# A routed expert layer in half tiles: ScalarE's weight copy two passes ahead, ring positions loaded in front of the waits

## The edit

On ScalarE the copy for the second half is made for the pass two ahead rather than one ahead, and stands behind the output rows of the pass before instead of in front of them; two copies come ahead of the loop. On ScalarE and VectorE the load of the ring's position stands at the head of the step, in front of the waits. TensorE's, GpSimd's and SyncE's programs are as before, and so are the buffers.

```diff
-                def copy_dn(i, p):
-                    both = dve.value_load(M.tile_info[0:1, bass.ds(number(i, p), 1)], min_val=0, max_val=top)
+                def ring_of_second(i, p):
+                    return dve.value_load(M.tile_info[0:1, bass.ds(number(i, p), 1)], min_val=0, max_val=top)
+
+                def copy_dn(i, p, both):
...
                 def step(i, p):
+                    both = ring_of_second(i, p)
                     dve.wait_ge(sem["silu_done"], number(i, p) + 1)
...
-                    copy_dn(i, p)
+                    copy_dn(i, p, both)
...
-                def copy_gu(i, p):
-                    both = act.value_load(M.tile_info[0:1, bass.ds(number(i, p), 1)], min_val=0, max_val=top)
+                def ring_of_second(i, p):
+                    return act.value_load(M.tile_info[0:1, bass.ds(number(i, p), 1)], min_val=0, max_val=top)
+
+                def copy_gu(i, p, both):
                     at = (both >> (NEXT_AT + RING_AT)) & (WRING - 1)
                     if later(i, 1):
                         act.wait_ge(sem["gu_psum"], number(i, p) - 1)
...
                 def step(i, p):
+                    if after(i, p, 2):
+                        both = ring_of_second(*after(i, p, 2))
                     act.wait_ge(sem["gu_psum"], number(i, p) + 1)
                     if later(i, 1):
                         act.wait_ge(sem["h_rows"], number(i, p) - 1)
                     nc.scalar.activation(silu[:, p, :], ps[:, 2 + p, 0:INNER], ACT.Silu).then_inc(sem["silu_done"], 1)
-                    if after(i, p, 1):
-                        copy_gu(*after(i, p, 1))
                     if after(i, p, -1):
                         out_rows(*after(i, p, -1))
-                copy_gu(0, 0)
+                    if after(i, p, 2):
+                        copy_gu(*after(i, p, 2), both)
+                copy_gu(0, 0, ring_of_second(0, 0))
+                copy_gu(0, 1, ring_of_second(0, 1))
                 steps(act, step)
```

## What the kernel has to compute

```python
# x: 2048 tokens x 512; 32 experts, inner width 192
shared = silu(x @ ws_gate) * (x @ ws_up) @ ws_down
topw, topi = top_k(softmax(x @ router_w), 4);  topw = topw / topw.sum(-1)
combine = zeros(2048, 32).at[token, topi].add(topw)
g = einsum('th,ehi->eti', x, w_gate);  u = einsum('th,ehi->eti', x, w_up)
routed = einsum('eti,te,eih->th', silu(g) * u, combine, w_down)
out = layernorm(x + shared + routed)
```

## Baseline

| | us |
|---|---|
| median of three runs | 2847.3 (2843.72 to 2849.22) |
| the profiled execution, its own time | 2848.94 |
| its span in the trace | 2847.4 |
| TensorE busy in the span | 2472.4 (87%) |
| ScalarE busy | 775.2 (27%) |
| VectorE busy | 1225.8 (43%) |
| the window 2400 to 2500: TensorE busy, ScalarE busy | 90.53, 39.18 |
| `own_gu` copies: first start, last start | 2249.5, 2714.9 |

### Its profile

One profiled execution on the slowest core, in us unless ns is written; L12 is line 12 of the kernel. 1 busy time (PEld: TensorE's weight loads), 2 busy tenths in 40 slices (PEclk: granted clock), 3 DMA queues, 4 the chain that ended last, 5 costly groups with the idle time before them and its releaser, 6 DMA issues. The chain is left out here.

```text
span 2847.4 us, 33150 instructions
## 1 busy us (share of the span) xinstructions
PE 2472.4 (87%) x10401; PEld 1037.7 (36%) x10402; DVE 1225.8 (43%) x1824; ACT 775.2 (27%) x1356; POOL 825.8 (29%) x844
## 2 busy tenths in 40 slices
PE   4469989989989768998998999796999799998987
PEld 1033343343444324334433433332444333333332
DVE  3846647647530236435533633421410133333347
ACT  1021131121121233263153335222000133333432
POOL 3716417327210222231221322110170022222245
PEclk7579989999989979798989989668999899999988
DMA  6401132031140100001000100004250246554446
GB/s 237 137 0 48 31 103 67 28 118 56 49 148 1 55 15 19 16 1 49 15 1 1 49 1 1 30 1 174 91 207 4 81 159 196 191 174 164 155 123 191
DMA packets 122553, 226.81 MB, mean 80 GB/s; under 512 B 11504, under 2 KB 55664, under 8 KB 122448
## 3 DMA queue, kind: packets, MB, share of 16 engines
q1 hardware_dynamic: 99408, 149.90, 16.2%
q0 software_dynamic: 23040, 75.52, 7.9%
HBM read 295.24 MB, written 79.82 MB: 132 GB/s over the span
## 5 line engine op out<-in xcount | busy, mean ns | idle before, releaser
L385 POOL TENSOR_TENSOR large<-xpT,dbc 128x512 f32<-128x512 f32 x224 | 291.7, 1331 | 88.3 <-DMA dbc<-delta_rows 64.8
L428 DVE TENSOR_TENSOR_SCAN large<-ps,large 128x512 f32<-128x512 f32 x256 | 290.9, 1196 | 38.2 <-POOL large L385 38.1
L2084 PE MATMUL ps_expert<-w_gu,rowsT 128*64 x640 | 226.9, 498 | 49.0 <-ACT own_gu L2185 47.1
L2087 PE MATMUL ps_expert<-own_gu,rowsT 128*64 128x384 f32 x640 | 227.3, 499 | 0.0
L913 PE MATMUL ps<-large,x_inT 128*128 128x512 f32 x384 | 197.2, 641 | 11.0 <-SPq L1577 10.1
L1148 DVE TENSOR_TENSOR sq<-sq 128x2048 f32<-128x2048 f32 (+1 forms) x64 | 95.5, 1492 | 227.1 <-POOL sq L1103 227.1
L2212 POOL DMA_DIRECT2D expert_out<-y_exp x80 | 52.4, 655 | 365.8 <-ACT y_exp L2176 358.2
L1478 DVE TENSOR_REDUCE most<-ps 128x2 f32<-128x256 f32 (+3 forms) x128 | 103.5, 823 | 126.5 <-PE ps L1260 126.2
L268 PE MATMUL ps<-large,ones_at 128*32 128x512 f32 x512 | 82.1, 718 | 87.3 <-DVE large L428 87.3
L2108 PE MATMUL ps_expert<-w_dn,hT_exp 96*64 x320 | 152.3, 598 | 2.1 <-issue 2.1
L2111 PE MATMUL ps_expert<-own_dn,hT_exp 96*64 96x512 f32 x320 | 152.3, 598 | 0.0
(11 more groups left out here) (291 smaller groups left out, 4140.7 us busy)
## 6 DMA issues: line engine op xcount, KB each, us to landing
w_gu<-in_w_gu SPq DMA_DIRECT2D x160, 768.0 KB
w_dn<-in_w_dn SPq DMA_DIRECT2D x160, 384.0 KB
expert_rows<-zeros SPq DMA_DIRECT2D x4, 5120.0 KB, 23.0
rows<-expert_rows POOLq DMA_DIRECT2D x80, 256.0 KB, 3.2
expert_out<-y_exp POOLq DMA_DIRECT2D x80, 256.0 KB, 2.5
dbc<-delta_rows SPq DMA_DIRECT2D x64, 256.0 KB, 3.2
x<-x SPq DMA_DIRECT2D x12, 1024.0 KB, 4.6
x_inT<-in_xT SPq DMA_DIRECT2D x4, 1024.0 KB, 6.7
```

Of the source, the lines that this page charges most:

```text
L385: nc.gpsimd.tensor_tensor(A.u[:, i % RING, :], A.xpT[:, c, :], A.dbc[:, s % DRING, :], ALU.mult).then_inc(sem["product"], 1)
L428: nc.vector.tensor_tensor_scan(A.h[:, i % HRING, :], decay_ps[:, c, s:s + 1].to_broadcast([P, S]), A.u[:, i % RING, :], 0.0, ALU.mult, ALU ...
L2084: nc.tensor.matmul(ps[0:PART, 2 + p, 0:2 * INNER], rowsT[:, p, k, 0:PART], w_gu[:, bass.ds(at, 1), k, :].rearrange("p a n -> p (a n)"), st ...
L2087: last = nc.tensor.matmul(ps[PART:P, 2 + p, 0:2 * INNER], rowsT[:, p, k, PART:P], own_gu[:, p, k, :], start=(k == 0), stop=(k == KC - 1), ...
```

## Measured

Faster: a run takes 0.86% less time than it did.

The kernel with the change takes 2819.93 us (median of four runs, 2819.27 to 2820.57), the kernel before, beside it, 2846.73 us. The ratio is 0.9914, with a 95% interval of 0.9899 to 0.9929: 27 us, or 0.9%, faster. The profiled execution took 2819.27 us, its span is 2817.7 us.

The account below looks back on a forecast made before the run. The prediction took TensorE to bound the expert block, with its regular gap before the gate and up products. It summed 2847.3 - 35 (gap closed) + 6 (earlier need for weights) to about 2818 us, range 2804 to 2839.

Parts of the forecast that it names:

- The gain is at most 47.1 us: TensorE's gap before the gate and up products, put down to ScalarE's copy into own_gu: closing it gains at most 47.1 us.
- A quarter of the gap, 12 us, stays because TensorE loads a ring position of its own: Before the gate and up products, TensorE's own load, hidden behind the copy, keeps a quarter; 35 us come back.
- The earlier need for the weights costs 6 us, since SiLU has slack before `h` is turned: On ScalarE, a new expert, at most 32 times, can hold up the copy and SiLU; estimated cost 6 us.
- VectorE's moved load is off the path: VectorE's moved ring-position load is off the path from SiLU to the next pass's products; no size given.

## Afterwards

### Why the time came out as predicted, and where two terms of the sum were wrong

The prediction was 2818 us, and the time was 2819.93 us. The main cause is the one it named: ScalarE's copy of the second half's weights, with the load of its ring position in front, ended after TensorE was ready for it, in every pass. That the number is only 2 us off is partly luck, as the steps below show. These are TensorE's gate and up products and its down products in the trace before, from the block's first SiLU to its last (busy, mean ns | idle before, releasers):

```profile
L2084 PE MATMUL ps_expert<-w_gu,rowsT 128*64 x632 | 222.0, 495 | 42.7 <-ACT own_gu L2185 40.7 <-issue 1.2 <-DMA w_gu<-in_w_gu 0.8
L2111 PE MATMUL ps_expert<-own_dn,hT_exp 96*64 96x512 f32 x313 | 147.4, 592 | 0.0
```

TensorE lost 42.7 us before the gate and up products; after the change a regular pass has no gap there and lasts 5.26 us, against a median of 5.80. With the loads alone moved the kernel took 2795.44 us, with the copy's lead alone 2822.97 us: either half takes the copy off the path.

Step by step:

- *The gain is at most 47.1 us.* The size came out, but the reading behind it was too large: the 47.1 us count the 6.4 us before the block's first products, which stayed, so the gaps that could close were 42.7 us. Two kernels came near 47: the one with the loads alone moved, and the changed kernel with SyncE issuing the weights two passes earlier (2795.26 us). Both are 46 to 47 us below the 2841.83 us that the kernel before took beside them. In their traces TensorE's busy time in the block fell as well, from 420.4 to 414.2 and 413.6 us; why is not shown.
- *A quarter of the gap, 12 us, stays because TensorE loads a ring position of its own.* This term was wrong as a steady cost: in a regular pass that load is hidden, and the gap is zero. It is laid open only where `h` comes late, 15 times, mostly at about 0.9 us: in these passes VectorE had `h` done 0.06 to 0.96 us before TensorE turned it, in the others 0.9 to 1.4 us. That the 15 gaps add up to 12.1 us, as the 12 us had it, is luck. Put in front of the turning of `h`, the load left 2.4 us of the 12.1, and the kernel took 2807.91 us, 9 us (by the ratios) to 12 us (by the medians) less than the changed one; this includes the clock, below.
- *The earlier need for the weights costs 6 us, since SiLU has slack before `h` is turned.* This was the term that was mis-sized most. Copied two passes ahead, the weights of a new expert were wanted 3.6 us before they landed in one late pass of the trace (7.7 us from issue to copy), and SiLU stands behind the copy in ScalarE's order. It came 2.1 us late, more than the 1.2 to 1.4 us by which `h` is early in a regular pass. 18 passes grew beyond 5.5 us. With the weights issued two passes earlier (and two more passes written out at either end of the loop), the time fell by 22 us (ratios) to 25 us (medians). That is what the earlier need costs, with the laid-open register load and the lower clock that follow from it. The late weights by themselves are about 13 us of it, twice the 6: so far the kernel with TensorE's load put in front (2807.91 us) is from this one (2795.26 us).

So 47 - 12 - 6 = 29 us was forecast, and about 46 - 24 = 22 us came from the expert block by these kernels, 20.8 us in the two traces (its first SiLU to its last went from 463.3 to 442.5 us). The two wrong terms, 18 us together against 22 to 25, are one mechanism, late weights that lay the register load open, and together they were too small. The rest of the 27 us, inside the interval of 20 to 29 us that the ratio leaves, is not in the block. The profiled execution reached the block's first copy at 2243.5 us instead of 2249.5 and took 124.0 us instead of 127.8 behind the block's last SiLU; but in the traces of the six kernels, one execution each and the same program outside the block, that start lies anywhere from 2243.5 to 2250.0 us and that end from 123.9 to 127.8. So it reads as scatter and no gain, and that it filled up the forecast is luck.

*VectorE's moved load is off the path*: the lead alone, with both loads in their old places, could not be told apart from the whole change, and before the down products, which read VectorE's copy, TensorE never stood idle in the trace before (0.0 us above). The moved load was not tried by itself.

### What to carry to other kernels

Where an engine waits, then reads a register from memory for the work behind the wait, put the read in front: here that alone, on ScalarE and VectorE, gave 46 us, more than the longer lead did. Working further ahead also moves the need for the inputs forward; the transfers' issue has to move by as much, or the gain goes to new waits, as 22 to 25 us of 47 did here. A gap that the profile puts down to a copy or a transfer that was long done is worth a look at the waiting engine's own register loads.

### What the runs showed of the hardware

A late `h` can cost more than its wait. In the late pass TensorE was busy 1.59 of 3.30 us, and in the 3.2 us that followed its granted clock was 0.51 instead of 1.00: 0.64 us from one pair of products to the next instead of 0.32. 29 of the 640 pairs took 0.48 us or more in the changed kernel, 12 before the change (all in the block's first two passes), 5 or 6 in three of the experiments and 16 with the lead alone; the 17 more than before are about 5 us, an estimate (17 x 0.3). In the changed kernel all but those of the block's first pass stand in four passes, where TensorE waited 0.78 to 1.92 us for `h` and then another 0.87 to 0.96 us for its register load. With that load put in front of the turning of `h`, waits for `h` of up to 1.13 us stayed, the gaps behind them were 0.24 us at most, and no pair outside the first pass ran slowly: here it took both waits. The Trainium skill, in "TensorE: Matmul & The Clock Gate", the part on the HAM clock gate, has two levels, 1.2 and 2.4 GHz, set by how busy the engine was of late; the 0.51 and 1.00 of this trace agree.

A load of a ring position took 0.30 us on TensorE's queue and 0.28 on ScalarE's (medians), but it delayed the work behind it by more, mostly 0.7 us from SiLU to the copy before the change and 0.9 us on TensorE in the late passes; register work follows each load in the traces. The Trainium skill, in "DMA: Bandwidth & Descriptors", its section on latency and other measured facts, gives a floor of about 600 ns for a tensor_load; the loads of this case, from SBUF, are shorter than that, and the measurement decides.
